# Cross attention: split maxima into rows of the Q tile, one product of 128 rows for two of the shifted scores

## The chip, the cores and the metric

One Trainium2 chip, one of its NeuronCores. The metric is the device time in microseconds of one execution of the whole program. The kernel is one decoder layer in a single launch, written with one instruction stream by hand for each engine (PE, DVE, ACT, POOL, and SP for most transfers) and semaphores between them.

## The reference

The layer takes `x` (4 batches, 512 positions, 128 features), a context of 77 positions a batch and its mask. Cut to what matters here:

```python
x = layernorm(x + causal_self_attention(x))        # 16 heads of 8, 4 key heads
x = layernorm(x + cross_attention(x, ctx, mask))   # below
x = layernorm(x + mixture_of_8_experts(x))

def cross_attention(query, ctx, mask):             # 16 heads of 8
    energy = einsum('nqhd,nkhd->nhqk', q, k)
    energy = where(mask == 0, -1e20, energy)
    attn = softmax(energy / sqrt(128), axis=-1)
    return einsum('nhqk,nkhd->nqhd', attn, v) @ W_out.T
```

## The kernel before, in words

**Units and slots.** Attention is cut into 32 units: units 0 to 15 are self attention (4 batches of 4 key heads), units 16 to 31 cross attention (4 batches of 4 groups of 4 heads). A unit passes through a pipeline of four slots, and every engine's stream is written slot by slot (`slot(it, k, ...)`, slot number 4 * it + k). In the slot that carries its number a unit is `new`: PE makes its scores (queries on partitions), DVE reduces them to the negative row maxima. One slot on it is `maxed`: PE transposes the maxima. Two slots on it is `now`: PE makes the scores again with the keys on partitions (`shifted`), with the maximum already subtracted in the product, and ACT takes the exponential. Three slots on it is `old`: PE multiplies with the values, ACT copies the result, PE transposes it and DVE divides by the sums (`norm`). A cross unit has four chunks (`c` = 0 to 3) in each of these steps; between the chunks of one unit the streams hold chunks of the others. The four slots of one batch carry its *tail* as well: output projection, residual, layer norm, and in the cross stage the routing to the experts.

**How a product of bf16 parts carries float32.** Queries and keys stand as three bf16 parts each; the 9 combinations of parts times 8 features fill 72 rows (`ROWS`) of the tiles `Q` and `K` or `K_cross`. Row 72 holds the mask's bias (times ones). For self attention rows 73 and 74 hold the maxima as two bf16 parts (times ones), written through a transfer. For cross attention (4 heads share one chunk row of PSUM, and each head has its own maxima), the maxima come in a second product: `mT_rows` has 8 rows (2 parts x 4 heads) of 512 maxima, ACT copies them from PSUM into one of two tiles (`max_rows`, in the old space of `mask_diff` and `ctxz`), and `head_rows` (in the space of `crest`) holds the 0/1 pattern that picks the two rows of head `c`. So a chunk of `shifted` was two products of 512 columns into the same bank, L598 and L600.

**What DVE does in a slot of the cross stage.** Four reduces (L1305), with steps of the tail between them; then, at the slot's end, the maxima as two bf16 parts, a cast (L1332) and a subtraction, "the split" (L1334), for which PE's transposes (L582) of the next slot wait; then `norm` of the old unit (L1136, L1147). In the tail's first slot DVE makes the residual (L1155) and the statistics (L1160, L1165), POOL makes `var_eps` and `rstd` (L1529, L1531), and in the second slot DVE normalises (`x_new`, L1173). In the third slot DVE picks the experts; `member` (L1200) is its last step, and PE's ranking (L674) waits for it.

**POOL in the self stage.** It masks the diagonal blocks of the exponentials, four times a slot (L1524), and PE's products with the values wait for these masks. Between the masks stand small jobs (`between_masks`): in slot 9 the zeros of `K_cross`, in slot 10 three memsets and in slot 11 two selects that build `head_rows`.

**SP** loads the Q tile of each unit (L424, 288 KB; a tile is free once the unit four places earlier has its last shifted product), the maxima's rows for self units (L451), and in slots 12 to 15 one quarter of `K_cross` each (L466), with the mask's row ahead of the first.

The engines take their instructions in order; what stands behind a waiting instruction waits with it. The lines before:

```python
def shifted(u, c):
    if c == 0 and u.cross:
        pe.wait_ge(heads_set, 1)
        pe.wait_ge(mT_out, u.count(1, 1))
    ...
        nc.tensor.matmul(bank[:, :], K_cross[:, u.cross_keys(c):u.cross_keys(c) + P],
                         Q[:, u.k, c, :], start=True, stop=False)
        last = nc.tensor.matmul(bank[:, :], head_rows[:, c, :], max_rows[u.off % 2][:, :], start=False, stop=True)
```

## Time and profile before

| what | value |
|---|---|
| median of 3 runs | 456.09 us (455.2 to 463.77) |
| the profiled execution | 457.48 us |
| its span, first to last instruction | 455.70 us |
| busy: PE, DVE, ACT, POOL | 384.6, 285.5, 253.1, 182.1 us |
| cross stage (units 16 to 31 in their four slots) | about 196 to 303 us of the span |
| granted TensorE clock, mean over the span | 0.928 |

The profile is of one execution. Times in its rows are microseconds from the span's start unless marked ns. A row of the timeline gives start, length, engine, line, operation, output <- input, shape, count, and in brackets how long the engine idled before it and who released it. In the chain of waits each piece is what the end of the program waited for at that time: an instruction, a transfer, or "issue", in which nothing that the profile shows was waited for. A product's record shows its whole latency; products overlap, so the spacing of their starts is what one costs in a row of them. The profile calls `K_cross`, which lies in the space of the early tiles, `early`.

### The profile page before, as it was taken

To read this page: it belongs to the slowest core of one execution; us is meant where nothing else is said; L and a number is where in the kernel's file an instruction comes from. 1 tells how busy PE (TensorE), PEld (TensorE's weight loads), DVE (VectorE), ACT (ScalarE), POOL (GpSimd) and SP (SyncE) were. 2 spreads that over 40 slices of the span, in tenths; PEclk is the share of its full clock that TensorE was granted. 3 is DMA by queue.
4 is the path that set the end of the run, shared out by engine and by line. 5 is a ranking of instruction groups with operands and counts; after the bars stand their busy time and mean duration, and the time that the engine had idled before them with its cause. 6 is when DMAs were issued, how large, how long until landed. Compare 5 with 4: busy or idle time off the path is not lost.

```text
span 455.7 us, 9911 instructions
## 1 busy us (share of the span) xinstructions
PE 384.6 (84%) x3001; PEld 222.3 (49%) x3002; DVE 285.5 (63%) x815; ACT 253.1 (56%) x511; POOL 182.1 (40%) x307
## 2 busy tenths in 40 slices
PE   8888999997999989988979989877698999999500
PEld 3544344443444444533535545445366877778400
DVE  6388667988888888763465686855763434334162
ACT  1103457775477576567667768664514655556314
POOL 3624433564653423232220105274731444444443
PEclk9989879999799999988999999997799999999955
DMA  5662126431112113012654212010112222221153
GB/s 202 200 183 68 36 57 188 127 102 33 51 61 91 50 49 95 31 29 73 177 121 131 58 52 77 26 36 25 53 47 61 59 63 61 64 64 35 35 184 92
DMA packets 30736, 36.94 MB, mean 81 GB/s; under 512 B 4685, under 2 KB 24285, under 8 KB 30573
## 3 DMA queue, kind: packets, MB, share of 16 engines
q1 hardware_dynamic: 20840, 24.17, 18.0%
q10 hardware_dynamic: 7589, 7.65, 6.2%
q0 software_dynamic: 2272, 4.69, 3.1%
q8 instruction: 19, 0.31, 0.3%
q14 instruction: 16, 0.13, 0.1%
HBM read 24.55 MB, written 11.77 MB: 80 GB/s over the span
## 4 chain that ended last, share of the span: by engine, by line
PE 58%; DVE 15%; ACT 7%; issue 7%; DMA 6%; POOL 5%; SPq 1%; ACTq 0%; POOLq 0%; DVEq 0%
PE ov L625 8%; PE sc L569 6%; DVE neg_max L1305 6%; PE mT L815 5%; PE st L605 5%; PE sc L800 4%; PE st L800 4%; DMA Q<-q_rows 3%; PE ov L618 3%; ACT probs L920 2%; PE tb L654 2%; PE sc L572 2%; PE oT L635 2%; PE st L598 1%; PE st L600 1%
## 5 line engine op out<-in xcount | busy, mean ns | idle before, releaser
L1305 DVE TENSOR_REDUCE neg_max<-sc 128x1 f32<-128x384 f32 (+4 forms) x240 | 137.2, 595 | 56.2 <-PE sc L572 33.6
L920 ACT ACTIVATE probs<-st 128x512 f32<-128x512 f32 (+1 forms) x176 | 93.9, 560 | 64.7 <-PE st L605 62.7
L1524 POOL TENSOR_SCALAR_AFFINE_SELECT probs<-probs 128x512 f32<-128x512 f32 x64 | 41.0, 642 | 87.5 <-ACT probs L920 86.8
L569 PE MATMUL sc<-K,Q 72*128 72x128 bf16 (+3 forms) x256 | 67.6, 315 | 9.6 <-DVE neg_max L1305 6.8
L605 PE MATMUL st<-Q,K 75*128 75x512 bf16 (+3 forms) x256 | 66.3, 312 | 5.3 <-ACT probs L920 4.1
L1622 POOL DMA_INDIRECT y_pairs<-probs,t_at x39 | 37.2, 953 | 58.3 <-ACT probs L1038 57.0
L625 PE MATMUL ov<-probs,v_unit 128*32 128x128 f32 (+3 forms) x512 | 48.3, 469 | 1.0 <-POOL probs L1524 1.0
L915 ACT ACTIVATE probs<-st 77x512 f32<-77x512 f32 x64 | 37.3, 592 | 18.3 <-PE st L600 17.8
L569 PEld LDWEIGHTS sc<-K,Q 72*128 72x128 bf16 x256 | 21.1, 99 | 52.5 <-DVE neg_max L1305 39.9
L572 PE MATMUL sc<-causal,ident_bf 128*128 128x128 bf16 (+2 forms) x176 | 44.5, 253 | 0.0
L1397 DVE COPY t_at<-early 128x2 uint32<-128x2 uint32 x39 | 7.0, 179 | 48.3 <-PE tb L792 48.3
L1028 ACT ACTIVATE probs<-sc 128x352 f32<-128x352 f32 x39 | 18.1, 463 | 32.2 <-PE st L800 32.2
L605 PEld LDWEIGHTS st<-Q,K 75*128 75x128 bf16 x256 | 22.6, 101 | 25.6 <-ACT probs L920 13.5
L1558 POOL DMA_INDIRECT x_sorted<-early,pair_row x32 | 31.3, 977 | 9.5 <-issue 9.2
L815 PE MATMUL mT<-wd_sb,probs 128*128 x234 | 32.7, 276 | 0.8 <-ACT probs L1038 0.7
L815 PEld LDWEIGHTS mT<-wd_sb,probs 128*128 128x128 f32 x234 | 29.2, 192 | 1.2 <-issue 1.2
L800 PE MATMUL sc<-w_hi,early 128*128 x78 | 24.6, 315 | 5.9 <-DVE probs L1403 3.4
L800 PE MATMUL st<-w_hi,early 128*128 x78 | 24.4, 313 | 0.0
L598 PE MATMUL st<-Q,early 128*128 128x512 bf16 x64 | 24.3, 380 | 0.0
L563 PEld LDWEIGHTS sc<-early,Q 128*128 128x128 bf16 x256 | 15.2, 99 | 18.0 <-DVE neg_max L1305 6.5
L1403 DVE TENSOR_TENSOR probs<-probs,st 128x352 f32<-128x352 f32 x39 | 20.3, 521 | 2.4 <-ACT probs L1028 1.5
L563 PE MATMUL sc<-early,Q 128*128 128x77 bf16 x256 | 19.9, 201 | 1.0 <-DMA Q<-q_rows 1.0
(243 smaller groups left out, 717.0 us busy)
## 6 DMA issues: line engine op xcount, KB each, us to landing
Q<-q_rows SPq DMA_DIRECT2D x32, 288.0 KB
early<-x_sorted SPq DMA_DIRECT2D x39, 65.0 KB, 1.8
probs<-y_pairs SPq DMA_DIRECT2D x8, 256.0 KB, 4.5
q_rows<-xparts SPq DMA_DIRECT2D x12, 128.0 KB, 2.4
early<-in_w_gate ACTq DMA_DIRECT2D x2, 748.0 KB, 4.7
early<-in_w_up ACTq DMA_DIRECT2D x2, 748.0 KB, 4.7
k_rows<-parts SPq DMA_DIRECT2D x3, 384.0 KB, 2.9
K<-k_rows SPq DMA_DIRECT2D x16, 72.0 KB
```

The costliest lines, as they stand in the source:

```text
L563: last = nc.tensor.matmul(bank[:, g * SK:(g + 1) * SK], Q[:, u.k, g, c * P:(c + 1) * P], K_cross[:, u.cross_keys(g):u.cross_keys(g) + SK], ...
L569: nc.tensor.matmul(bank[:, n * w:(n + 1) * w], Q[0:ROWS, u.k, g, i * P:(i + 1) * P], K[0:ROWS, u.k, 0:w], start=(n == 0), stop=False, skip ...
L572: last = nc.tensor.matmul(diag, ident_bf[:, :], causal[:, 0:len(heads), :], start=False, stop=True, skip_group_check=True)
L605: last = nc.tensor.matmul(bank[:, n * w:(n + 1) * w], K[0:ALL_ROWS, u.k, j * P:(j + 1) * P], Q[0:ALL_ROWS, u.k, g, j * P:S], start=True, s ...
L625: last = nc.tensor.matmul(ov[g * VW:(g + 1) * VW, n * P:S], v_unit[:, u.k, n, :], probs[:, u.off % 2, a:a + w], start=(n == 0), stop=(n == ...
L800: last = nc.tensor.matmul(bank[:, 0:I], t_xT[:, x.half, m * P:(m + 1) * P], wt[:, w, bass.ds(e * I + IS, I)], start=(m == 0 and wt is w_hi ...
L815: last = nc.tensor.matmul(yb[:, 0:D], t_hT[x.half][:, j * P:(j + 1) * P], wd_sb[:, bass.ds(e * HID_N + j, 1), :].rearrange("p a d -> p (a ...
L915: nc.scalar.activation(probs[0:SK, u.off % 2, c * S:(c + 1) * S], bank[0:SK, :], ACT.Exp, scale=float(D) ** -0.5).then_inc(p_ready, 1)
L920: nc.scalar.activation(probs[:, u.off % 2, a:a + w], bank[:, 0:w], ACT.Exp, scale=float(HD) ** -0.5).then_inc(p_ready, 1)
L1305: nc.vector.tensor_reduce(to, of, AX_X, ALU.max, negate=True).then_inc(s_used, 1)
L1524: pool.affine_select(out=diag, in_=diag, compare_op=ALU.is_ge, fill=0.0, base=0, pattern=[[0, G], [1, P]], channel_multiplier=-1).then_inc ...
L1622: pool.indirect_dma_start(y_pairs[:, :], bass.IndirectOffsetOnAxis(ap=t_at[:, x.n, 0:1], axis=0), t_y[:, x.n, :], None).then_inc(y_stored[ ...
```

## The change

The 8 rows of maxima go to rows 96 to 103 (`TURNED`) of the Q tile, and the 0/1 pattern goes to the same rows of `K_cross`, as constants. Then one product over 128 rows gives the shifted scores of a chunk.

- ACT's copy writes the 8 rows for head group 0 of the Q tile (`Q[96:104, k, 0, :]`). PE's transposes put them on partitions 96 to 103 of PSUM so that the partitions agree.
- DVE copies them on to the other three groups (8 partitions, 3 x 512 elements, one instruction for each cross unit) after a wait for ACT's copy; a new semaphore, `max_spread`, tells PE. PE waits for it ahead of the unit's second shifted chunk.
- PE's scores use rows 0 to 95 only, so that rows 96 to 103, which belong to maxima, stay out.
- POOL: the memsets and selects for `head_rows` go; eight selects of 1232 elements on 128 partitions write the ones into `K_cross` (two for each of its four quarters), after the masks j = 0, 1, 2 of slots 10 and 11 and j = 0, 1 of slot 12.
- SP: a quarter of `K_cross` is loaded only after POOL's ones are set; two quarters each in slots 14 and 15 in place of one each in slots 12 to 15.

```diff
+TURNED = 96
-        mT_rows = mT[0:2 * G, 0:S // 2].bitcast(BF16)
+        mT_rows = mT[TURNED:TURNED + 2 * G, 0:S // 2].bitcast(BF16)
...
 SP, units():
-                    if isinstance(it, int) and it == 3:
-                        if k == 0:
+                    if isinstance(it, int) and it == 3 and k > 1:
+                        if k == 2:
                             sp.wait_ge(c_stored, PARTS * PARTS * 16)
-                            sp.wait_ge(k_cross_zeroed, QT)
+                            sp.wait_ge(heads_set, 1)
...
-                        sp.dma_start(K_cross[0:ROWS, k * n:(k + 1) * n],
-                                     c_rows[k].rearrange("d r p g n -> (d r p) (g n)")).then_inc(k_cross_in, 16)
+                        for v in range(2 * (k - 2), 2 * (k - 1)):
+                            sp.dma_start(K_cross[0:ROWS, v * n:(v + 1) * n],
+                                         c_rows[v].rearrange("d r p g n -> (d r p) (g n)")).then_inc(k_cross_in, 16)
 PE, scores():
-                        last = nc.tensor.matmul(bank[:, g * SK:(g + 1) * SK], Q[:, u.k, g, c * P:(c + 1) * P],
-                                                K_cross[:, u.cross_keys(g):u.cross_keys(g) + SK], start=True, stop=True)
+                        last = nc.tensor.matmul(bank[:, g * SK:(g + 1) * SK], Q[0:TURNED, u.k, g, c * P:(c + 1) * P],
+                                                K_cross[0:TURNED, u.cross_keys(g):u.cross_keys(g) + SK], start=True, stop=True)
 PE, shifted():
+                if c == 1 and u.cross:
+                    pe.wait_ge(max_spread, u.count(1, 1 - UNITS))
...
-                    nc.tensor.matmul(bank[:, :], K_cross[:, u.cross_keys(c):u.cross_keys(c) + P],
-                                     Q[:, u.k, c, :], start=True, stop=False)
-                    last = nc.tensor.matmul(bank[:, :], head_rows[:, c, :], max_rows[u.off % 2][:, :], start=False, stop=True)
+                    last = nc.tensor.matmul(bank[:, :], K_cross[:, u.cross_keys(c):u.cross_keys(c) + P],
+                                            Q[:, u.k, c, :], start=True, stop=True)
 ACT, slot():
-                            nc.scalar.copy(max_rows[maxed.off % 2][0:2 * G, :], mT_rows).then_inc(mT_out, 1)
+                            nc.scalar.copy(Q[TURNED:TURNED + 2 * G, maxed.k, 0, :], mT_rows).then_inc(mT_out, 1)
 DVE, slot(), after the reduces and ahead of the cast and the split:
+                if maxed.exists and maxed.cross:
+                    dve.wait_ge(mT_out, maxed.count(1, 1))
+                    turned = Q[TURNED:TURNED + 2 * G, maxed.k, :, :]
+                    nc.vector.tensor_copy(turned[:, 1:G, :], turned[:, 0:1, :].to_broadcast([2 * G, G - 1, S])).then_inc(max_spread, 1)
 POOL, between_masks():
-                    pool.memset((crest, mask_diff, ctxz)[j][:, 0:S // 2], 0.0).then_inc(const_0, 1)
...
-                    pool.affine_select(out=head_rows[:, :, :], in_=head_rows[:, :, :], compare_op=ALU.not_equal, fill=1.0, base=-j * G,
-                                       pattern=[[-1, G], [0, P]], channel_multiplier=1).then_inc((const_0, heads_set)[j], 1)
+                piece = 3 * (n - (2 * BODY + 2)) + j
+                if 2 * BODY + 2 <= n <= 2 * BODY + 4 and j < 3 and piece < 2 * KV:
+                    a, v = piece // KV, piece % KV
...
+                    of_v = K_cross[:, v * G * B * SK:(v + 1) * G * B * SK].rearrange("p (g n) -> p g n", g=G)
+                    pool.affine_select(out=of_v, in_=of_v, compare_op=ALU.not_equal, fill=1.0, base=-(TURNED + a * G),
+                                       pattern=[[-1, G], [0, B * SK]], channel_multiplier=1).then_inc(
+                                           heads_set if piece == 2 * KV - 1 else const_0, 1)
```

On PE, from the projection of a middle batch (`tb<-wout_sb`) to the transposes of the maxima and the values of that slot (`sc` scores, `st` shifted scores, `mT` maxima turned, `ov` values), before:

```order
L654 MATMUL tb<-wout_sb,attnT 128x128 x4
L563 MATMUL sc<-early,Q 128x77 x4
L598 MATMUL st<-Q,early 128x512
L600 MATMUL st<-mask_diff,crest 128x512
L582 MATMUL mT<-ident_bf,max_parts 8x128 x4
L618 MATMUL ov<-probs,v_unit 32x512 x4
L563 MATMUL sc<-early,Q 128x77 x4
L598 MATMUL st<-Q,early 128x512
L600 MATMUL st<-mask_diff,crest 128x512
```

and now:

```order
L655 MATMUL tb<-wout_sb,attnT 128x128 x4
L563 MATMUL sc<-early,Q 128x77 x4
L600 MATMUL st<-Q,early 128x512
L582 MATMUL mT<-ident_bf,max_parts 8x128 x4
L619 MATMUL ov<-probs,v_unit 32x512 x4
L563 MATMUL sc<-early,Q 128x77 x4
L600 MATMUL st<-Q,early 128x512
```

One product a chunk is gone; nothing else on PE changes its place.

On DVE, from the statistics in a tail's first slot to the first pair of normalised rows, before:

```order
L1165 BN_AGGR mean_var<-stats 128x2 x4
L1332 CAST max_parts<-neg_max 128x16
L1334 TENSOR_TENSOR max_parts<-neg_max,max_parts 128x16
L1136 RECIPROCAL recip<-oT 128x16
L1147 TENSOR_TENSOR attn<-oT,recip 128x4x32
L1305 TENSOR_REDUCE neg_max<-sc 128x4
L1173 TENSOR_SCALAR x_new<-z,mean_var,rstd 128x128 x2
```

and now:

```order
L1166 BN_AGGR mean_var<-stats 128x2 x4
L1330 COPY Q<-Q 8x1536
L1337 CAST max_parts<-neg_max 128x16
L1339 TENSOR_TENSOR max_parts<-neg_max,max_parts 128x16
L1137 RECIPROCAL recip<-oT 128x16
L1148 TENSOR_TENSOR attn<-oT,recip 128x4x32
L1306 TENSOR_REDUCE neg_max<-sc 128x4
L1174 TENSOR_SCALAR x_new<-z,mean_var,rstd 128x128 x2
```

The copy stands between the statistics and the cast, ahead of everything else at the slot's end; the same holds in each of the 16 slots.

On POOL, the masks of slot 10 (`probs`) with the jobs between them, before:

```order
L1524 AFFINE_SELECT probs<-probs 128x4x128
L1580 MEMSET crest 128x256
L1524 AFFINE_SELECT probs<-probs 128x4x128
L1580 MEMSET mask_diff 128x256
L1524 AFFINE_SELECT probs<-probs 128x4x128
L1580 MEMSET ctxz 128x256
L1524 AFFINE_SELECT probs<-probs 128x512
```

and now:

```order
L1529 AFFINE_SELECT probs<-probs 128x4x128
L1590 AFFINE_SELECT early<-early 128x1232
L1529 AFFINE_SELECT probs<-probs 128x4x128
L1590 AFFINE_SELECT early<-early 128x1232
L1529 AFFINE_SELECT probs<-probs 128x4x128
L1590 AFFINE_SELECT early<-early 128x1232
L1529 AFFINE_SELECT probs<-probs 128x512
```

Each memset of 256 elements has become a select of 1232; slot 11 is the same, where two selects of 512 stood after the first two masks and nothing after the third.

## Rows read from the trace of the kernel before

**Rows 1.** The page, part 4: shares of the chain by engine.

```profile
PE 58%; DVE 15%; ACT 7%; issue 7%; DMA 6%; POOL 5%; SPq 1%; ACTq 0%; POOLq 0%; DVEq 0%
```

**Rows 2.** Stretches: from:to, length, busy PE, PEld, DVE, ACT, POOL, PE clock, DMA.

```profile
248.99:271.22 22.23, 19.49 (x190) 10.97 (x190) 16.73 (x76) 16.58 (x32) 2.15 (x6) 1.00 0.20 55
...
293.46:303.00 9.54, 9.54 (x66) 4.54 (x66) 4.34 (x19) 7.18 (x14) 5.04 (x6) 1.00 0.07 22
```

**Rows 3.** Groups by line and shape: busy us, mean ns; idle us before, releasers.

```profile
L600 PE MATMUL st<-mask_diff,crest 128*128 128x512 bf16 x32 | 12.1, 379 | 0.0
...
L569 PEld LDWEIGHTS sc<-K,Q 72*128 72x128 bf16 x256 | 21.1, 99 | 52.5 <-DVE neg_max L1305 39.9 <-issue 9.2 <-DMA K<-k_rows 0.6
...
L563 PEld LDWEIGHTS sc<-early,Q 128*128 128x128 bf16 x256 | 15.2, 99 | 18.0 <-DVE neg_max L1305 6.5 <-issue 5.4 <-DMA Q<-q_rows 1.8
```

**Rows 4.** Chain by line: 216:303, 216:226.7, 226.7:249, 249:271.3 (like 271.3:293.5), 293.5:303.

```profile
by line: PE ov L618 14.2%; DMA Q<-q_rows 11.8%; PE st L598 7.8%; PE st L600 7.5%; PE sc L563 6.0%; PE tb L654 5.3%; issue 4.9%; DVE neg_max L1305 4.7%; DVE x_new L1173 3.9%; POOL rstd L1531 3.6%; PE mT L582 3.5%; ACT probs L915 3.4%; PE tb 
by line: DMA Q<-q_rows 52.3%; PE ov L618 8.6%; PE st L600 6.2%; PE st L598 6.0%; PE sc L563 5.6%; ACT probs L915 5.6%; PE tb L648 5.5%; ACT attnT L959 4.5%; PE st L605 3.8%; PE tb L654 3.5%; PE mT L582 2.4%; issue 1.2%
by line: DMA Q<-q_rows 21.1%; PE ov L618 12.2%; PE sc L563 8.0%; PE st L600 7.9%; PE st L598 7.7%; issue 7.0%; PE tb L654 6.9%; DVE x_new L1173 5.1%; POOL rstd L1531 4.7%; PE mT L582 4.1%; PE tb L661 3.0%; ACT xparts L963 2.7%; ACT attnT L9
by line: PE ov L618 12.3%; DVE neg_max L1305 8.1%; PE tb L654 6.9%; PE sc L563 6.3%; PE st L600 5.9%; PE st L598 5.8%; issue 5.8%; ACT probs L915 5.3%; DVE x_new L1173 5.0%; POOL rstd L1531 4.7%; PE tb L667 4.4%; PE mT L582 3.5%; DVE stats 
by line: PE ov L618 33.7%; PE st L598 18.9%; PE st L600 15.9%; PE tb L654 12.2%; PE oT L635 9.2%; PE tb L661 4.6%; PE tb L667 3.3%; PE mT L582 2.8%
```

**Rows 5.** The chain's pieces in order of time: start, length, what.

```profile
236.31 0.39 PE mT L582 x4
...
238.88 4.71 DMA Q<-q_rows
...
260.07 0.26 PE mT L582 x3
...
265.57 0.20 DVE member L1200
```

**Rows 6.** Timeline of DVE at 230, 256 and 259.

```profile
230.47 0.48 DVE L1305 TENSOR_REDUCE neg_max<-sc 128x4 f32<-128x308 f32 x1 [0.19 <-PE sc L563]
...
255.70 0.60 DVE L1173 TENSOR_SCALAR x_new<-z,mean_var,rstd 128x128 f32<-128x128 f32 x2 [0.44 <-POOL rstd L1531]
...
258.82 0.18 DVE L1334 TENSOR_TENSOR max_parts<-neg_max,max_parts 128x16 bf16<-128x16 f32 x1
```

**Rows 7.** DVE by line (ns min/median/max); the last from the groups by shape.

```profile
L1237 DVE CAST pair_row<-pair_row_f x4: 172/172/172, 267.0 to 324.2; 128x8 uint32<-128x8 f32 x4
...
L1099 DVE CAST parts<-early x1: 427/427/427, 15.1 to 15.1; 128x512 bf16<-128x512 f32 x1
...
L1398 DVE COPY early<-tb x39: 278/283/286, 341.3 to 422.9; 128x256 bf16<-128x256 bf16 x39
...
L1305 DVE TENSOR_REDUCE neg_max<-sc 128x1 f32<-128x512 f32 x64 | 41.6, 687 | 12.6 <-PE sc L572 12.6
```

**Rows 8.** POOL's selects by line, its fourth mask of slot 10, PE's last values.

```profile
L1583 POOL TENSOR_SCALAR_AFFINE_SELECT crest<-crest x2: 634/636/639, 148.2 to 151.3; 128x512 bf16<-128x512 bf16 x2
...
L1493 POOL TENSOR_SCALAR_AFFINE_SELECT up_to<-up_to x1: 275/275/275, 22.3 to 22.3; 1x64 f32<-1x64 f32 x1
...
142.79 0.63 POOL L1524 TENSOR_SCALAR_AFFINE_SELECT probs<-probs 128x512 f32<-128x512 f32 x1
...
143.47 0.86 PE L625 MATMUL ov<-probs,v_unit 128*32 128x256 f32 x16
```

**Rows 9.** Timeline of POOL and DVE in the self stage, at 116.

```profile
115.64 0.64 POOL L1524 TENSOR_SCALAR_AFFINE_SELECT probs<-probs 128x512 f32<-128x512 f32 x1
115.85 1.38 DVE L1173 TENSOR_SCALAR x_new<-z,mean_var,rstd 128x128 f32<-128x128 f32 x2
```

**Rows 10.** SP's last load of `K_cross`; PE's cross scores by line (first to last start).

```profile
180.46 0.42 SPq L466 DMA_DIRECT2D early<-c_rows  x1
...
L563 PE MATMUL sc<-early,Q x256: 195/199/266, 195.8 to 291.2; 128*128 128x77 bf16 x128
```

15 lines of the change are left out of this document (6 added, 9 removed).

## The prediction

> **What bounds the kernel now.** I read the profile in this order: the shares of the chain of waits, the stretches of the cross stage, the chain by line in each stretch, the chain's single pieces, and then the rows that price the new instructions.
>
> PE holds 58% of the chain that ended last, DVE 15%, ACT 7% [rows 1]. The change works in the cross stage, where units 16 to 31 run (216 to 303 us), and a little in the self stage. In one middle batch of the cross stage (248.99 to 271.22) PE is busy 19.5 of 22.2 us, but DVE 16.7 and ACT 16.6 as well; in the last stretch PE is busy all of 9.54 us, DVE 4.34. The granted clock is 1.00 in all of it [rows 2], so no term below touches it.
>
> So PE leads, but the two others are not far behind, and the chain changes engine several times in each batch. The removed product (L600) shows 379 ns a record [rows 3], but products overlap; what one is worth is its piece of the chain, 0.21 to 0.23 us. There are 64 of them, 13.7 us if all stood in line. Only 7.5% of the 87 us are on the chain: 6.5 us, 30 pieces [rows 4]. That is the most that the removal can give.
>
> **The change part by part.**
>
> *PE: 64 products and their 64 weight loads go.* The loads run beside products. By stretch the chain holds three pieces of L600 up to 226.7, eight up to 249, six in each of the two middle batches, seven at the end [rows 4]. Scores on 96 rows in place of 128: weight loads of 72 rows and of 128 rows both take 99 ns [rows 3], so nothing.
>
> *ACT's copy* of 8 rows keeps shape and place; only its target changes. Nothing.
>
> *DVE: 16 copies of 8x1536 bf16 come in,* each at the end of a slot's reduces, ahead of the cast and the split of the next unit's maxima, ahead of `norm`, and so ahead of the next slot's reduces. No row shows this copy. One-source rows from SBUF: 8 elements 0.172 us, 512 elements 0.427, so 0.51 ns an element and 0.95 us for 1536; from PSUM with 2 bytes on both sides 256 elements 0.283, so 0.45 ns and 0.86 us. A reduce takes 0.687 for 512, 1.02 ns an element, which would be 1.74 us: the upper bound, since no row is slower than that without POOL in its way. If the gains of the first two rows combined, 0.25 ns an element would give 0.56, the lower bound [rows 7]. I take 0.70, between that and the 2-byte row.
>
> The Trainium skill ("VectorE: DVE Perf Modes", section "The perf-mode tier table (the rule you actually need)") has 2-byte copies within SBUF run at four elements a cycle, 693 ns for 2048; an estimate from it is 0.56 us for this copy, the lower bound. By that the sum below would end at 454.9 in place of 455.8. The 0.427 us row is what two a cycle would give; no row here shows four.
>
> The copy waits for ACT's copy of the same unit. Behind it on DVE stand the cast and the split, for which PE's transposes wait one slot later. ACT copies after its second exp of a slot and DVE comes to the wait after its fourth reduce, so I cost the wait itself at nothing and the copy's length in full. PE's second shifted product of the next slot waits for it too; it comes with or after the transposes' own wait, so it is not counted twice.
>
> *Up to 226.7:* three pieces go, 0.64 us.
>
> *226.7 to the transfer at 238.88.* Two pieces ahead of the reduce at 230.47 go, but DVE idled only 0.19 there before PE released it [rows 6], so 0.19. Then the chain runs through DVE into the transposes at 236.31 [rows 5], and the copy stands right in that place: +0.70. Two more pieces, 0.43. Together +0.08.
>
> *The Q load of 4.71 us* [rows 5] keeps its length, so the four products of the slot beside it give nothing. In the slot behind it four go (0.85), but ACT's four exps, two copies and the attention copy then bind; I count 0.65. Sum up to 249: -0.64 + 0.08 - 0.65 = -1.2.
>
> *Two middle batches.* The chain meets the end of a DVE slot three times.
> First, ahead of `x_new`: DVE had 0.44 us to spare there, waiting for POOL's rstd [rows 6]. With 0.21 gained on PE and 0.70 added, it is late by 0.05. If POOL's small operations behind the statistics must wait until the copy is through (as a DVE pair waited for a POOL mask at 115.85 [rows 9]), rstd itself is 0.5 late.
> Second, ahead of PE's transposes at 260.07: the split ends at 259.0, 1.07 us early [rows 5, 6]. PE comes 0.64 earlier through three lost pieces, DVE 0.70 later through the copy. The transposes end up between 0.28 earlier (first case) and 0.17 later (second).
> Third, ahead of `member` at 265.57, on which PE's ranking waits: no slack, +0.70; two lost pieces behind it give 0.42 back.
> So a batch comes out between 0 and +0.45; I take +0.25, twice: +0.5.
>
> *The last stretch* could give 1.5 us (seven pieces), but the normalised rows come through POOL's rstd, which PE does not hasten: between -0.8 and -0.1, I take -0.4.
>
> *POOL: in slots 10 to 12 eight selects of 1232 elements replace three memsets and two selects of 512.* A select takes 0.636 us for 512 elements and 0.275 for 64, so 1.22 us for 1232 [rows 8]. Those after the first two masks of a slot fit into POOL's waits. The one after the third mask of slots 10 and 11 does not: the fourth mask stood at 142.79 to 143.42, PE's last values need it about 0.5 us after 143.47 [rows 8]. It would now end near 144.4, so PE loses about 0.4 us, twice: +0.8. From below nothing (a later wait may swallow it), from above 2.0, since DVE's casts can be held too.
>
> *SP: the loads of the keys move* from four slots into two. The last was issued at 180.46, and the first cross scores stand at 195.8 [rows 10]; one more issue of half a microsecond is covered by 15 us. If that cover were gone it would cost that issue and one transfer.
>
> **Sum.** +0.8 - 1.2 + 0.5 - 0.4 = -0.3. The profiled execution took 457.48 (455.70 of span and 1.78 around it), so 457.2 for such a one. It lies 1.39 above the median of the runs, 456.09, so the forecast is 455.8: no change that can be measured.
>
> **Rivals.**
> *All of PE's pieces count.* The copies hide, ACT and DVE give way, and the 6.5 us go: 456.1 - 6.5 + 0.8 = 450.4. For it: PE's busy share and the last stretch. Against it: DVE's 0.19 and 0.44 us of slack [rows 6].
>
> *DVE takes one element a step.* Then a copy is 1.74 us and decides at the end of every slot. Up to 249 the sum is -0.2; in each middle batch `x_new` comes 1.6 late, the transposes after it 2.3, and the third meeting adds 1.74 - 0.42: +3.6 a batch; the last stretch +1.0. That makes 456.1 + 0.8 - 0.2 + 7.2 + 1.0 = 464.9, slower by 1.9%. It turns from gain to loss once the copy is above some 0.75 us. For it: reduces do run so. Against it: both copy rows [rows 7].
>
> *POOL holds the copy.* A two-source or one-source DVE instruction in SBUF stretches while POOL works: at 115.85 a pair of `x_new` took 1.38 us beside a mask and its successor, where 0.60 is usual [rows 6, 9]. In the first slot of each tail POOL's variance and rstd start at the very moment at which the copy would. If POOL is first, the copy starts after rstd and 1.15 us of DVE's work follow it: `x_new` 1.55 late, a batch +1.5, the last stretch +0.3, in all 456.1 + 0.8 - 1.2 + 3.0 + 0.3 = 459.0. Against it: DVE's next instruction stands without a wait, POOL's waits for a semaphore.
> The Trainium skill ("SBUF — State Buffer", section "Who interferes with whom") describes this as a lock: a DVE copy that uses both ports and a POOL instruction exclude each other for the whole instruction, whoever starts first. The stretched pair agrees with it.
>
> **How the numbers follow.** Forecast 0.64, all pieces 0.13, one element a step 0.08, POOL first 0.15. The forecast's own terms span 454.0 (copy 0.56, POOL nothing) to 458.8 (copy 0.95, POOL 2.0). With POOL's case and some of both others the range is 452.0 to 460.0; the ends of the first two rivals, some 0.2, stay outside. About 2% (9.1 us) can be told from no change: beyond 465.2 lies about half of the slow rival, with some unnamed loss 0.07; below 447 hardly anything, since even all pieces give 450.4: 0.04; the rest, 0.89, within.
>
> **What would show it.** In the changed profile the copy (8x1536 on DVE, 16 times) should take 0.56 to 0.95 us, PE's busy time in 216 to 303 should fall by some 13 us while the stretch shortens by about 1; the wait of PE's transposes for the split should grow; the third stretch's `member` should come 0.3 to 0.9 us later after the statistics; values in slots 11 and 12 should wait for a mask. The forecast is wrong if the stretch loses over 4 us, if the copy takes over 1.2 us, or if POOL's selects cost the self stage over 2 us.

## The result and the profile after

The changed kernel took 464.02 us (median of four, 461.93 to 468.14) against 456.04, a ratio of 1.018 with an interval of 1.012 to 1.024; on another chip, in a later group, 1.0115 (1.0045 to 1.0186). It is slower by one to two per cent. The forecast was 455.8 with a range of 452 to 460, so the forecast missed, on the slow side. Single executions of one kernel lie up to 2.5% apart (452.82 to 464.06 us for the kernel before on one chip), so the ratios leave out those more than 1.5% above a kernel's fastest, and each has its 95% interval.

The profiled execution took 463.20 us, with a span of 461.34, so 5.6 us more of span than the one before. The chain by engine (the page, part 4), to be compared with [rows 1]:

```profile
PE 49%; DVE 20%; issue 9%; POOL 7%; DMA 7%; ACT 5%; SPq 1%; ACTq 0%; POOLq 0%; DVEq 0%
```

PE lost nine points of the chain and DVE won five. The cross stage falls into batches from one output projection (`L655`) to the next. Three of them after, as stretches (from:to, length, busy PE, PEld, DVE, ACT, POOL, granted clock, DMA share, GB/s):

```profile
226.86:250.32 23.46, 18.37 (x162) 10.17 (x165) 17.51 (x51) 15.98 (x30) 3.23 (x7) 0.85 0.46 115
250.32:275.23 24.91, 18.10 (x170) 10.53 (x173) 20.52 (x78) 16.75 (x32) 2.07 (x6) 0.93 0.17 52
275.23:300.50 25.27, 19.12 (x166) 11.15 (x169) 20.35 (x79) 16.76 (x32) 9.79 (x13) 0.86 0.18 54
```

Before, each was 22.2 to 22.3 us long, PE was busy in 19.49 of the middle one and the clock stood at 1.00 [rows 2, 4]. Now DVE is busier than PE in two of the three, and the clock is at 0.85 to 0.93: part of each batch ran at the lower of its two levels (1.00 is 2.4 GHz, 0.50 is 1.2). The chain by line of the second and third batch, against the fourth line of [rows 4]:

```profile
by line: PE ov L619 14.6%; DVE Q L1330 11.5%; issue 9.4%; DVE neg_max L1306 9.3%; PE sc L563 5.5%; PE st L600 5.4%; ACT probs L916 4.8%; PE tb L655 4.6%; PE mT L582 4.3%; DVE x_new L1174 4.1%; PE tb L668 4.0%; DVE stats L1161 3.1%; PE tb L6
by line: DVE Q L1330 15.1%; PE ov L619 14.9%; DVE neg_max L1306 8.8%; issue 8.3%; PE sc L563 6.6%; PE st L600 5.8%; PE tb L655 4.6%; DVE x_new L1174 4.5%; PE mT L582 4.2%; PE tb L668 3.9%; PE tb L649 3.4%; DVE stats L1161 3.1%; PE tb L662 2
```

`L1330` is the new copy: 11.5% of 24.91 us is three copies, 15.1% of 25.27 is all four of that batch. The new rows by form (busy us, mean ns, idle before):

```profile
L600 PE MATMUL st<-Q,early 128*128 128x512 bf16 x53 | 22.3, 426 | 4.9 <-DVE Q L1330 4.9
...
L1330 DVE COPY Q<-Q 8x1536 bf16<-8x1536 bf16 x16 | 15.2, 949 | 0.5
...
L1590 POOL TENSOR_SCALAR_AFFINE_SELECT early<-early 128x1232 bf16<-128x1232 bf16 x8 | 9.9, 1244 | 0.0
```

A copy takes 0.949 us. DVE idled 0.5 us ahead of all sixteen together, so it hardly waits for ScalarE's copy. PE waits 4.9 us in all for DVE's copies ahead of the second shifted products.

What happens at `member`, in the chain's pieces of the second batch (compare 265.57 in [rows 5]):

```profile
265.55 0.55 DVE top_i L1191 x4
...
266.42 0.95 DVE Q L1330
...
267.61 0.17 DVE max_parts L1339
...
268.44 0.20 DVE member L1201
...
268.69 0.19 PE tb L675
...
270.18 1.71 PE ov L619 x5
```

`member` stands 18.12 us behind the batch's start (268.44 - 250.32); before it was 16.58 (265.57 - 248.99). PE's timeline at the same place (in brackets the idle time before):

```profile
265.15 0.38 PE L600 MATMUL st<-Q,early 128*128 128x512 bf16 x1
268.69 0.19 PE L675 MATMUL tb<-member,earlier 128*128 128x32 bf16 x1 [3.16 <-DVE member L1201]
```

and the stretch behind it:

```profile
268.69:271.90 3.21, 3.21 (x24) 1.07 (x25) 2.24 (x9) 1.17 (x2) 0.00 (x0) 0.53 0.02 5
```

DVE is 1.5 us later and PE, with less to do, 0.2 earlier, so PE stood idle for 3.16 us, where it was 1.41 before; behind that the mean clock is 0.53, and five products of `ov` that take 0.86 us elsewhere in this execution take 1.71. The same happens at 293.78 in the third batch.

### The profile page after: what moved, and what is told of

It reads as the page before. It is cut to its first block, busy times and chain, and to the rows that moved or that the text cites. A ratio compares the mean times of both kernels' runs of the same rounds, so it can differ in the third digit from the quotient of the medians.

```text
span 461.3 us, 9797 instructions
## 1 busy us (share of the span) xinstructions
PE 378.1 (82%) x2910; PEld 220.3 (48%) x2938; DVE 302.2 (65%) x831; ACT 254.3 (55%) x511; POOL 189.6 (41%) x310
## 4 chain that ended last, share of the span: by engine, by line
PE 49%; DVE 20%; issue 9%; POOL 7%; DMA 7%; ACT 5%; SPq 1%; ACTq 0%; POOLq 0%; DVEq 0%
DVE neg_max L1306 7%; PE ov L626 6%; PE mT L816 5%; PE sc L569 5%; PE st L606 4%; PE sc L801 4%; PE st L801 4%; PE ov L619 3%; DVE Q L1330 2%; ACT probs L921 2%; DMA Q<-q_rows 2%; POOL probs L1529 2%; DVE x_new L1174 2%; POOL early L1590 2%; PE st L600 1%
## 5 line engine op out<-in xcount | busy, mean ns | idle before, releaser
L921 ACT ACTIVATE probs<-st 128x512 f32<-128x512 f32 (+1 forms) x176 | 93.9, 560 | 64.2 <-PE st L606 62.2
L569 PE MATMUL sc<-K,Q 72*128 72x128 bf16 (+3 forms) x256 | 66.6, 311 | 9.6 <-DVE neg_max L1306 7.9
L1529 POOL TENSOR_SCALAR_AFFINE_SELECT probs<-probs 128x512 f32<-128x512 f32 x64 | 41.1, 643 | 80.1 <-ACT probs L921 79.5
L626 PE MATMUL ov<-probs,v_unit 128*32 128x128 f32 (+3 forms) x512 | 46.9, 455 | 1.8 <-POOL probs L1529 1.7
L572 PE MATMUL sc<-causal,ident_bf 128*128 128x128 bf16 (+2 forms) x163 | 39.1, 240 | 0.0
L600 PE MATMUL st<-Q,early 128*128 128x512 bf16 x53 | 22.3, 426 | 4.9 <-DVE Q L1330 4.9
L563 PEld LDWEIGHTS sc<-early,Q 96*128 96x128 bf16 x256 | 15.6, 103 | 19.6 <-issue 7.8
L801 PE MATMUL st<-w_hi,early 128*128 x78 | 24.4, 313 | 0.0
L563 PE MATMUL sc<-early,Q 96*128 96x77 bf16 x256 | 21.1, 209 | 2.4 <-DMA Q<-q_rows 1.7
L619 PE MATMUL ov<-probs,v_unit 128*32 128x512 f32 x128 | 22.7, 715 | 0.0
```

The costliest lines, as they stand in the source:

```text
L563: last = nc.tensor.matmul(bank[:, g * SK:(g + 1) * SK], Q[0:TURNED, u.k, g, c * P:(c + 1) * P], K_cross[0:TURNED, u.cross_keys(g):u.cross_ ...
L569: nc.tensor.matmul(bank[:, n * w:(n + 1) * w], Q[0:ROWS, u.k, g, i * P:(i + 1) * P], K[0:ROWS, u.k, 0:w], start=(n == 0), stop=False, skip ...
L572: last = nc.tensor.matmul(diag, ident_bf[:, :], causal[:, 0:len(heads), :], start=False, stop=True, skip_group_check=True)
L626: last = nc.tensor.matmul(ov[g * VW:(g + 1) * VW, n * P:S], v_unit[:, u.k, n, :], probs[:, u.off % 2, a:a + w], start=(n == 0), stop=(n == ...
L801: last = nc.tensor.matmul(bank[:, 0:I], t_xT[:, x.half, m * P:(m + 1) * P], wt[:, w, bass.ds(e * I + IS, I)], start=(m == 0 and wt is w_hi ...
L921: nc.scalar.activation(probs[:, u.off % 2, a:a + w], bank[:, 0:w], ACT.Exp, scale=float(HD) ** -0.5).then_inc(p_ready, 1)
```

## The experiments

At the start two theories stood against each other: the *clock theory* (the loss is the lower level of the clock, because PE has less to do and waits longer) and the *copy theory* (the loss is the copies' time on the chain). POOL's selects in slots 10 to 12 were a third suspect.

All profiles are compared by two stretches, cut at the starts of DVE's split (`L1339` after, `L1334` before): from unit 24's to unit 31's, seven slots in which no load of Q is waited for, and from unit 19's to unit 31's.

| kernel | ratio to before | 24 to 31, us | clock | 19 to 31, us | clock |
|---|---|---|---|---|---|
| before, first profile | | 37.9 | 1.00 | 65.7 | 1.00 |
| before, second (e15) | 0.998 (0.993-1.003) | 37.9 | 1.00 | 66.2 | 1.00 |
| after, first | 1.018 (1.012-1.024) | 44.2 | 0.88 | 73.1 | 0.88 |
| after, second (e14) | 1.0115 (1.0045-1.0186) | 42.8 | 0.92 | 72.0 | 0.91 |
| e1 product twice | 1.020 (1.015-1.026) | 43.1 | 0.96 | 74.1 | 0.93 |
| e2 copy as words | 1.010 (1.004-1.016) | 43.6 | 0.88 | 72.0 | 0.91 |
| e3 before, with copy | 1.011 (1.003-1.018) | 41.2 | 1.00 | 71.7 | 0.95 |
| e4 before, one product | 0.988 (0.982-0.995) | 36.0 | 1.00 | 63.8 | 0.95 |
| e5, e17 copy early | 1.010 (1.003-1.017), 1.003 (0.999-1.007) | 41.2, 41.1 | 0.96 | 68.6, 68.5 | 0.95 |
| e6, e16 selects elsewhere | 1.024 (1.014-1.033), 1.012 (1.006-1.018) | 44.2, 41.9 | 0.88, 0.96 | 73.1, 70.9 | 0.88, 0.93 |
| e7 product not waiting | 1.011 (1.003-1.019) | 42.8 | 0.92 | 71.9 | 0.91 |
| e8 fed while waiting | 1.014 (1.007-1.021) | 40.6 | 1.00 | 69.1 | 0.98 |
| e12, e18 early, selects elsewhere | 1.000 (0.994-1.006), 1.004 (1.000-1.008) | 41.0, 41.1 | 0.96 | 68.0, 68.5 | 0.95 |
| e13 DMA from unit 24 | 0.999 (0.995-1.003) | 36.0 | 1.00 | 64.2 | 0.95 |

Every ratio is to executions of the kernel before on the same chip in the same group. The groups differ (medians of the kernel before from 454.03 to 459.13 us), so an expected time, which was stated with 456 and 464 in mind, is judged by ratio and stretch and not by microseconds alone.

**e1, the product twice.**

```
-    last = nc.tensor.matmul(bank[:, :], K_cross[...], Q[:, u.k, c, :], start=True, stop=True)
+    for _ in range(2):
+        last = nc.tensor.matmul(bank[:, :], K_cross[...], Q[:, u.k, c, :], start=True, stop=True)
```

> The changed kernel, with each shifted product of the cross stage issued twice into the same bank; the first result is overwritten. PE has the 64 products more that the change took away; copy, its two waits and POOL's selects stay. Clock theory (the loss of the changed kernel is the granted clock, 0.88 in 216 to 303 us where it was 1.00, because PE has less to do and waits longer): the clock of that stretch goes back to 0.98 or more and the time to 456 to 459 us, though PE does more. Copy theory (the loss is the length of 16 copies of 0.95 us on the chain): the copies stay on the chain, the 64 products come on top, 464 to 468 us.

468.08 us, ratio 1.020: the clock theory in its plain form fell. With PE's work restored the clock of 24 to 31 rose from 0.88 or 0.92 to 0.96, but the stretch stayed at 43.1. PE's waits ahead of its rankings in the second and third batch went from 3.16 us to 2.51 and 2.58 only.

**e2, the copy as words.**

```
+    words = turned.bitcast(F32)
+    nc.vector.tensor_copy(words[:, 1:G, :], words[:, 0:1, :].to_broadcast([2 * G, G - 1, S // 2]))
```

> The changed kernel, with VectorE's copy written as 8x768 words of 4 bytes in place of 8x1536 of 2 bytes: the same bytes. If the engine moves as many elements a step as before, the copy takes about 0.55 us in place of 0.95. Copy theory: ten of the sixteen copies are on the chain, so 10 x 0.4 = 4 us less, 459 to 461 us. Clock theory: the shorter wait counts once itself and once through the clock, if PE then stays at the upper level: 456 to 461 us, with the clock of 216 to 303 us saying which part it is. If neither holds, 463 to 465.

The copies by line and form:

```profile
L1331 DVE COPY Q<-Q x16: 948/949/950, 210.7 to 299.2; 8x768 f32<-8x768 f32 x16
```

Half as many elements took the same 949 ns, so the run says nothing of a shorter copy; its 462.63 us, 1.010, has an interval that overlaps the changed kernel's.

**e3, the kernel before with the copy.**

```
+    if maxed.exists and maxed.cross:
+        dve.wait_ge(mT_out, maxed.count(1, 1))
+        nc.vector.tensor_copy(K[96:96 + 2 * G, 0:G - 1, :], max_rows[maxed.off % 2][0:2 * G, :].unsqueeze(1).to_broadcast([2 * G, G - 1, S]))
```

> The kernel before, with the 16 copies of VectorE added at the same place behind the same wait for ScalarE's copy, but written to rows that nobody reads, so PE does not wait for them and keeps its second product. Copy theory: VectorE's copies cost by themselves what was lost, 461 to 465 us at a clock of 1.00. Clock theory: PE stays fed, the clock of 216 to 303 us stays at 0.98 or more, and the copies cost what delays VectorE's own chain, 456 to 460 us.

**e4, the kernel before with one product.**

```
-    nc.tensor.matmul(bank[:, :], K_cross[...], Q[:, u.k, c, :], start=True, stop=False)
-    last = nc.tensor.matmul(bank[:, :], head_rows[:, c, :], max_rows[u.off % 2][:, :], start=False, stop=True)
+    last = nc.tensor.matmul(bank[:, :], K_cross[...], Q[:, u.k, c, :], start=True, stop=True)
```

> The kernel before without its second shifted product (the maxima are not taken off in the cross stage), and nothing in its place: no copy, no new wait, no select. Copy theory: up to the 6.5 us of chain that the products held are gained, 450 to 455 us at a clock near 1.00. Clock theory: with PE less fed the clock of 216 to 303 us falls in some stretches even here (0.85 to 0.97), and of the gain little or nothing is left, 454 to 461 us.

The stretch of 24 to 31 in e3:

```profile
256.70:297.86 41.16, 33.41 (x320) 18.67 (x320) 35.59 (x137) 28.61 (x55) 10.93 (x18) 1.00 0.18 56
```

and in e4:

```profile
254.97:290.94 35.97, 28.35 (x294) 16.59 (x293) 28.73 (x130) 27.16 (x55) 12.19 (x19) 1.00 0.23 65
```

Both stand at the upper level, so these are prices without the clock: seven copies (6.6 us) cost 3.2 us of the stretch (41.16 - 37.92), and the removed products alone give back 1.9 (37.9 - 36.0). In the whole, e3 (463.61 us) is 1.1% slower and e4 (454.66 us) 1.2% faster than the kernel before, which took 459.13 in that group. From 456 those would be 461 and 451: the low end of the copy theory's range for e3 and inside it for e4, so the removal does about what it was counted for. The clock theory was right of one thing: e4's clock falls to 0.95 in 19 to 31 with no copy at all. Its lower level lies at 233.95 to 240.78 us and begins in a wait of PE of 2.54 us for the normalised rows; in both profiles of the kernel before that wait is 2.1 us, and the clock stays at 1.00.

**e5, the copy early.**

```
 for c in range(steps):
+    if c == (2 if k == 2 else 3) and maxed.exists and maxed.cross:
+        dve.wait_ge(mT_out, maxed.count(1, 1))
+        turned = Q[TURNED:TURNED + 2 * G, maxed.k, :, :]
+        nc.vector.tensor_copy(turned[:, 1:G, :], turned[:, 0:1, :].to_broadcast([2 * G, G - 1, S])).then_inc(max_spread, 1)
```

The same lines behind the last reduce go.

> The changed kernel, with VectorE's copy ahead of the fourth reduce of its slot (in the third slot of a batch ahead of the third) in place of behind the last one. ScalarE's rows are there by then or about 0.4 us later, and VectorE idles 0.4 to 1.3 us ahead of these reduces anyway. Place theory (what costs is that the copy stands between the last reduce and the split, member and the next slot's reduces, and that PE's second product waits for it): most of the copies go off the chain, PE's wait for them goes, 456 to 460 us. Length theory (VectorE has no room for 15 us more of work, wherever it stands): 462 to 465. Clock theory: as the place theory, if PE's waits of 3.2 us ahead of its ranking fall below 2 us, and only with the clock of 226 to 292 us at 0.95 or more.

Units 19 to 31 took 68.6 us in place of 73.1 and 72.0, and the total 459.47 us, 1.010. PE at its ranking in the second batch:

```profile
264.44 0.21 PE L675 MATMUL tb<-member,earlier 128*128 128x32 bf16 x1 [2.24 <-DVE member L1201]
```

The wait is 2.24 us in place of 3.16, and the clock still fell at it (24 to 31 at 0.96); behind the next one, 2.31 us in the third batch, it did not. So the earlier place saves time, and a part of that is clock; e16 to e18 below separate the two.

**e6, the selects elsewhere.**

```
-    piece = 3 * (n - (2 * BODY + 2)) + j
-    if 2 * BODY + 2 <= n <= 2 * BODY + 4 and j < 3 and piece < 2 * KV:
+    at = [(n_at, j_at) for n_at in (10, 11) for j_at in (0, 1, 3)] + [(13, 0), (13, 1)]
+    if (n, j) in at:
+        piece = at.index((n, j))
```

> The changed kernel, with the eight selects of GpSimd at other places: three in each of slots 10 and 11 (behind the first, second and last mask), none in slot 12, two in slot 13. In slot 12 the two selects stood beside VectorE's x_new, two instructions of which took 1.28 us in place of 0.68. If the selects cost the self stage 2 us as the start of unit 12 suggests (12.2 us after that of unit 11 before, 14.3 with the product twice, 15.1 after): 461 to 463 us, units 11 to 12 in 12.2 to 13 us. If that delay is the clock's alone (it was low for 3.4 us there): unchanged, 463 to 465, and the delay stays.

The splits of units 11 and 12 came 12.2 us apart as before, and the total was still 465.55 us, 1.024 (1.014 to 1.033): a miss. In the changed kernel the selects do hold DVE in slot 12. Its timeline there, POOL's first:

```profile
158.65 1.24 POOL L1590 TENSOR_SCALAR_AFFINE_SELECT early<-early 128x1232 bf16<-128x1232 bf16 x1
...
160.43 1.24 POOL L1590 TENSOR_SCALAR_AFFINE_SELECT early<-early 128x1232 bf16<-128x1232 bf16 x1
```

```profile
158.19 1.78 DVE L1174 TENSOR_SCALAR x_new<-z,mean_var,rstd 128x128 f32<-128x128 f32 x2
...
160.84 1.16 DVE L1174 TENSOR_SCALAR x_new<-z,mean_var,rstd 128x128 f32<-128x128 f32 x2
```

Two pairs of `x_new` take 1.78 and 1.16 us, where they took 0.84 and 0.62 in this slot of the kernel before and a pair 0.60 in [rows 6]. With the selects there, the splits of units 11 and 12 are 14.2 us apart in four profiles at full clock and 15.1 to 15.3 in four others, where the clock fell. Without selects in slot 12 they are 12.2 us apart in six profiles at full clock, but 14.5 in six others where the clock fell, the second profile of the kernel before (e15) among them: the 2.0 us are a price at full clock only. And what is saved there is not there any more at unit 19. Without the selects in slot 12 the clock falls somewhere around 199 to 221 us, in all twelve such profiles; in e6's repetition:

```profile
210.90:221.10 10.20, 9.53 (x61) 3.49 (x62) 3.42 (x8) 5.17 (x10) 3.65 (x8) 0.50 0.38 114
```

In the kernel before as well:

```profile
202.00:208.80 6.80, 6.54 (x45) 2.47 (x41) 2.28 (x7) 3.38 (x6) 1.81 (x5) 0.50 0.32 91
```

and with the selects in slot 12 it does not, in any of eight profiles; in the second one of the changed kernel:

```profile
199.00:220.00 21.00, 15.79 (x167) 7.34 (x167) 11.40 (x30) 15.13 (x30) 7.18 (x16) 1.00 0.42 121
```

From unit 11 to 19 the two profiles of the kernel before take 72.7 and 74.2 us, those of the changed kernel 75.9 and 73.1, those with the selects elsewhere 75.1 and 76.8. Why the one fall comes in place of the other was not tried and stays open.

**e7, the product that doesn't wait.**

```
-    nc.vector.tensor_copy(turned[:, 1:G, :], turned[:, 0:1, :].to_broadcast(...)).then_inc(max_spread, 1)
+    nc.vector.tensor_copy(K[TURNED:TURNED + 2 * G, 0:G - 1, :], turned[:, 0:1, :].to_broadcast(...)).then_inc(max_spread, 1)
-    if c == 1 and u.cross:
-        pe.wait_ge(max_spread, u.count(1, 1 - UNITS))
```

> The changed kernel, but VectorE copies the rows to a place nobody reads, and PE's second product doesn't wait for the copy (the maxima are taken off for the first of the four heads only). The copies keep length and place. Wait theory (PE's wait of 5 us in all ahead of the second product is what the change adds beyond the copy): 459 to 461 us. If the copy's place on VectorE is the cause and PE would wait elsewhere instead: 463 to 465.

Its 459.39 us lies in the wait theory's range, but the kernel before took 454.03 in that group. The ratio, 1.011, can't tell it from the changed kernel's second measurement, 1.0115, and the stretch of 24 to 31 is that kernel's to a tenth of a microsecond, first e14, then e7:

```profile
252.47:295.30 42.83, 31.01 (x288) 18.26 (x293) 35.72 (x137) 29.50 (x55) 10.80 (x18) 0.92 0.16 52
```

```profile
250.11:292.87 42.76, 30.35 (x288) 18.12 (x294) 35.73 (x136) 29.09 (x55) 10.83 (x18) 0.92 0.17 50
```

So PE's wait for the copy costs nothing of its own: in these stretches e14's PE waits 2.7 us for the copy, and e7's waits 3.5 us for the split a moment later, at the transposes.

**e8, fed while waiting.**

```
+    for _ in range(8):
+        nc.tensor.matmul(mT[0:64, :], ident_bf[:, 0:64], causal[:, :, :].rearrange("p g k -> p (g k)"), start=True, stop=True)
     rank_pairs(last_tail.n)
```

> The changed kernel, with eight products of 512 columns that nobody reads on PE ahead of each of its four rankings, where it waits 3.2 us for member (1.7 us of work at full clock). Clock theory: PE stays at the upper level behind these waits (the lower level began at 268.9 and 292.8 us, inside or right behind them), and the stretch of 226 to 300 us gets 3 to 5 us shorter: 459 to 461 us. If the lower level is only a sign of waiting and costs little, or doesn't depend on these waits: 463 to 465.

The stretch of 24 to 31:

```profile
251.54:292.16 40.62, 31.83 (x304) 18.49 (x309) 35.37 (x137) 29.43 (x56) 11.05 (x18) 1.00 0.17 53
```

Work that nobody reads, put into the wait ahead of the rankings, holds the clock at 1.00 and makes the stretch 2.2 to 3.6 us shorter (42.8 and 44.2 less 40.6). The clock theory is right of this part. In the total, 460.54 us and 1.014 (1.007 to 1.021), no gain can be told: behind unit 31's split this profile needs 165.8 us to the span's end, where the two of the changed kernel need 160.7 and 162.8.

**e9 to e11: three mended, the spread by DMA, the kernel before fed.** e9 joins the early copy, the selects elsewhere and unread products (eight ahead of each ranking, three ahead of each transpose of the normalised rows); e10 has a DMA in place of DVE's copy, for which PE's second product then waits; e11 is the kernel before with e9's unread products.

```
+    if maxed.exists and maxed.cross:
+        sp.wait_ge(mT_out, maxed.count(1, 1))
+        turned = Q[TURNED:TURNED + 2 * G, maxed.k, :, :]
+        sp.dma_start(turned[:, 1:G, :], turned[:, 0:1, :].to_broadcast([2 * G, G - 1, S])).then_inc(max_in[maxed.k], 16)
```

> The changed kernel with three things mended together: the copy early as in the run with the copy early, the selects as in the run with the selects elsewhere, and products that nobody reads where PE waits longest (eight ahead of each ranking, three ahead of each transpose of the normalised rows in the second slot of a batch). Theory now: three separate losses, the selects beside x_new in slot 12 (2 us, 3.5 with the clock), the copy's place (4.5 us with its part of the clock), and the clock behind PE's waits (up to 4). Then units 11 to 15 take 42 us, units 19 to 31 take 65 to 67 us at a clock of 0.97 or more, and the time is 452 to 456, as the kernel before or a little under it. If the copies have a price of their own wherever they stand: units 19 to 31 stay above 68 us and the time is 457 to 460.

> As the run with three things mended, but the three groups are written by a DMA that SyncE issues behind ScalarE's copy, and VectorE copies nothing. If VectorE's time is what the change lacks: units 19 to 31 in 63 to 66 us, 450 to 455 us. If the transfer lands later than PE's second product wants it (about 2.2 to 3.2 us behind ScalarE's copy; transfers of the profile take 1.8 us and more, and 4.7 where a load of Q is in the queue): PE waits for it in most slots, units 19 to 31 in 68 to 75 us, 457 to 465 us.

> The kernel before with the same unread products as in the two other runs of this group (eight ahead of each ranking, three ahead of each transpose). In its profile the clock of 226 to 292 us was 1.00 without them and PE waited 1.4 us ahead of a ranking, so they should gain nothing and cost at most what doesn't fit into the waits, 4 x 0.3 us: 455 to 458 us. If they gain 2 us or more, the kernel before loses to the clock as well in most of its executions, and a gain of the mended kernel isn't the change's.

In this order: 462.07 (1.012, 1.008 to 1.016), 462.37 (1.011, 1.005 to 1.017) and 463.52 us (1.009, 1.005 to 1.014). e9 missed its 452 to 456, though its units 19 to 31 took the expected 66.8. e11, which was expected at 455 to 458, shows one reason: the unread products alone make the kernel before slower by 0.9%. Feeding PE is a probe, not a remedy. e10's units 24 to 31 took 36.4 us, but 11 to 19 took 78.5: early in the cross stage PE waits for the transfers of the rows, 5.6 us in three waits.

**e12 to e15: two mended, DMA where it has room, both kernels again.** e12 is e5 and e6 together. e13 is e12 with e10's DMA for units 24 to 31 only.

> The changed kernel with the copy early and the selects elsewhere, and no unread products. The two losses that are cured without PE's help: units 11 to 15 in 42 us at the upper level of the clock (44 to 45 if it falls there), units 19 to 31 in 66 to 69 us, and none of the 3 to 8 us that the unread products seem to cost behind unit 31 (160 to 163 us there). If the losses add up as the stretches say (8 us less 4.5 less 2 to 3.5): 455 to 458 us, no difference from the kernel before. If the run with three mended was slow for another reason than its unread products: 460 to 463.

> As the run with copy early and selects elsewhere, but from unit 24 on the groups are spread by a DMA of SyncE (as in the run by DMA, where the steps of these units took 21.2 us for four units where the kernel before took 22.2), and VectorE's copy stays for units 16 to 23, where SyncE's queue is full. If VectorE's time is what is short in the middle batches: units 24 to 31 in 36 to 37 us (37.9 before, 44.2 changed), 450 to 456 us, which would be faster than both. If the transfers land too late without the unread products: units 24 to 31 in 39 us or more, 457 or more.

> The changed kernel once more, on the chip of this group, for a second profile and a narrower interval. If the fall of the clock behind PE's waits belongs to the change: the lower level again right behind the rankings of the second and third batch, units 19 to 31 in 72 to 74 us, ratio 1.013 to 1.024. If it was this one profile's: units 19 to 31 in 67 to 70 us.

> The kernel before once more, for a second profile. If its clock of 1.00 in 226 to 292 us belongs to it: units 19 to 31 in 65 to 67 us again, and no lower level behind its rankings. If the clock falls there in its executions too: 68 us or more, and a part of the loss isn't the change's.

e12: 460.00 us, 1.000 (0.994 to 1.006). The second profiles say whose the clock is. PE's ranking in e14:

```profile
264.72 0.19 PE L675 MATMUL tb<-member,earlier 128*128 128x32 bf16 x1 [3.16 <-DVE member L1201]
```

with the stretch behind it:

```profile
264.72:268.00 3.28, 3.28 (x28) 1.31 (x29) 2.58 (x10) 1.75 (x3) 0.21 (x1) 0.65 0.02 5
```

The same ranking in e15:

```profile
267.98 0.19 PE L674 MATMUL tb<-member,earlier 128*128 128x32 bf16 x1 [1.42 <-DVE member L1200]
```

and e15's stretch of 24 to 31:

```profile
256.36:294.29 37.93, 32.80 (x318) 18.52 (x322) 29.07 (x130) 28.52 (x54) 11.97 (x19) 1.00 0.20 62
```

In each of its two profiles the changed kernel has the wait of 3.16 us twice and the lower level at it both times; the kernel before has 1.4 us twice and none: this fall belongs to the change. It is not seen in the spans of these two profiles, 458.1 us for e14 and 458.2 for e15: e14 is 3.7 us earlier at unit 11's split, ahead of any copy, and 5.8 us longer from unit 19 to 31. Single spans are not enough to price the change. e13's stretch of 24 to 31, with no copy on DVE:

```profile
253.66:289.67 36.01, 27.57 (x288) 16.71 (x293) 28.75 (x130) 28.25 (x54) 12.27 (x19) 1.00 0.24 64
```

36.0 us, e4's value: without the copy the change keeps all of its 1.9 us there. Its total, 455.92 us and 0.999 (0.995 to 1.003), is the lowest of the changed forms, beside e12's 1.000, and can't be told from the kernel before; units 16 to 23 still have DVE's copies.

**e16 to e18: the mends apart and together, on one chip.**

> The kernel with the selects elsewhere once more (copy at its place of the change), on one chip with the two below. Its first run gained 3.5 us in units 11 to 15 and nothing in the total, 1.014 to 1.033 times the kernel before. If the selects cost what the stage shows, 2 us: a ratio of 1.006 to 1.012. If the time that they free is lost again further on: 1.012 to 1.024, as the changed kernel.

> The kernel with the copy early once more (selects at their place of the change). If the copy's place is the larger loss: a ratio of 1.003 to 1.010, units 19 to 31 in 68 to 69 us, no lower level behind the ranking of the second batch or only 3.4 us of it. If only both mends together help: 1.010 to 1.018.

> Copy early and selects elsewhere once more, beside the two kernels with one mend each. If the two losses add: 0.997 to 1.004, below both by what the other loses there. If its ratio of 1.000 was the chip's: 1.006 to 1.012.

Selects elsewhere 1.012 (1.006 to 1.018), copy early 1.003 (0.999 to 1.007), both 1.004 (1.000 to 1.008). The early copy is what pays; moving the selects adds nothing that can be told.

e16 shows more. Its cross stage is the changed kernel's, copy at the slot's end included, and PE waits 3.16 and 3.17 us ahead of the rankings of the second and third batch. But the clock fell at the first of them only. The second, and the stretch behind it:

```profile
294.17 0.19 PE L675 MATMUL tb<-member,earlier 128*128 128x32 bf16 x1 [3.17 <-DVE member L1201]
...
294.17:297.40 3.23, 3.23 (x39) 1.98 (x40) 3.13 (x11) 2.48 (x6) 0.02 (x1) 1.00 0.00 0
```

So the wait's length alone does not decide it. Of twelve such waits of 3.15 to 3.17 us (the changed kernel twice, e2, e6, e7, e16), eleven have the lower level begin in them or within 1.2 us behind them. With the copy early it is four of eight waits of 2.23 to 2.31 us (e5, e12, e17, e18). What decides was not found.

The batch without a fall gives the price of the change at the upper level, with no unread products. The second and third batch, from projection to projection, of e16 and then of e17:

```profile
251.12:275.78 24.66, 17.74 (x171) 10.37 (x174) 20.49 (x78) 16.64 (x32) 2.08 (x6) 0.93 0.17 53
275.78:299.21 23.43, 16.31 (x166) 9.84 (x169) 20.45 (x80) 16.64 (x32) 9.81 (x13) 1.00 0.17 58
...
247.84:272.14 24.30, 17.71 (x171) 10.15 (x174) 20.36 (x76) 16.52 (x32) 2.12 (x6) 0.93 0.18 53
272.14:295.14 23.00, 16.23 (x166) 9.65 (x169) 20.91 (x80) 16.51 (x32) 9.81 (x13) 1.00 0.20 60
```

At the clock of 1.00 a batch takes 23.4 us with the copy behind the last reduce (both batches of e8 as well) and 22.9 to 23.1 with it early (e5, e9, e12, e17, e18), where the kernel before takes 22.2. The earlier place is worth 0.4 us a batch; the rest of its gain is that the clock falls less often. Without DVE's copy (e13's third batch) it is 21.0, as in e4, and with the copies added to the kernel before (e3) 23.9.

## Why the prediction was wrong

**The sum of a batch.** For a middle batch, from projection to projection, the runs give the terms one by one, all at the clock of 1.00: 22.2 us before; 1.2 less for the products (e4); 1.7 more for four copies (e3), which makes 22.7; measured with both 23.4 (e8, e16's third batch), so 0.7 is not separated. That is +1.2 a batch where the forecast had +0.25. The lower level adds 1.0 to 1.9 more (24.4 to 25.3 us in the two profiles of the changed kernel). In two batches: +0.5 forecast, +2.4 at the upper level, +4.7 and +5.7 measured. The stretches from unit 24 to 31 show the same order with a somewhat larger loss, as the change also moves the splits at which they are cut: unit 31's comes 1.5 us later against the next projection, unit 24's 0.9 against the one ahead of it.

**PE's products.** Right in size: at most 6.5 us, of which the forecast spent a part; e4 gained 1.2% (0.5 to 1.8), about 5.3 us.

**The copy's length** was taken as 0.70, between 0.56 and the 0.95 that the one-source row of 512 elements gave [rows 7]. It is 0.949: the row was right, the middle value had nothing behind it. The prediction's own turning point from gain to loss, 0.75 us, lay below it. The Trainium skill ("VectorE: DVE Perf Modes", section "What auto-detection actually checks") has a second condition beside the tier table: for a single source, two ports are used only where the outermost dimensions of source and target, those of one element left out, are both even or equal. By the code the target can be read as one run of 1536 elements and the source as three repetitions of 512. 949 ns for 1536 elements of 2 bytes and 949 for 768 of 4 agree with one port in both; that this is the reason is not shown, as a form with an even outermost dimension wasn't tried.

**The copy's place** was counted in three meetings a batch, one in full and two with slack (0.44 us and 1.07 us). The chain holds three, then four copies a batch. With 0.949 in place of 0.70 the forecast's own meetings would give 0.30 at `x_new`, 0.18 at the transposes and 0.53 at `member`, about +0.7 a batch (an estimate from [rows 5, 6] and the copy's length). So half of the miss at the upper level is the copy's length. The slack was real for one delay, but the copies of a batch follow each other: from the end of the statistics to the end of the next slot's split DVE needs 6.44 us in the second batch where it needed 4.89, about two copies less the 0.44 us. Where the other 0.5 us a batch goes was not traced. `member` came 1.54 us later in its batch; 0.3 to 0.9 was forecast.

**The clock.** "The granted clock is 1.00 in all of it, so no term below touches it" is the step that failed most: a term put at nothing that took 2.3 to 3.3 us of two batches. It was a fact of the kernel before, and the prediction worked out both halves of what ended it: PE earlier at the ranking, `member` later. It never added them to the wait, which went from 1.41 to 3.16 us (1.54 later and 0.21 earlier). The lower level came at eleven of twelve such waits and at none of four of 1.4 us, and not where unread products filled the wait (e8). The Trainium skill ("TensorE: Matmul & The Clock Gate", section "HAM oscillation — how this bites in real kernels") tells of waits between tiles behind which every tile starts at the lower level. This case's traces agree for those eleven; the twelfth wait, e16's 3.17 us, had the clock at 1.00 behind it, and there the measurement decides.

**The waits.** DVE's wait for ScalarE's copy costs nothing, as forecast (0.5 us in sixteen copies). PE's wait for the copy was "not counted twice": e7 shows that this was right.

**POOL's selects** were put at +0.8 (0 to 2.0) for masks in slots 10 and 11. Units 10 and 11 came 11.5 us apart in place of 10.8, near that. The larger delay, 2.0 us at full clock, came in slot 12, and 1.5 of it are the two pairs of `x_new` beside the selects; [rows 9] had shown such a pair and was used for a rival only. In the total none of it shows (e6, e16, e18).

**The rivals.** POOL never held the copy (sixteen copies between 948 and 949 ns), nor the copy POOL: in the second batch `var_eps` starts 0.06 us behind the copy's start. One element a step did not come (1.74 us); its 464.9 is near the result, but through a copy that doesn't exist. That all of PE's pieces count was near what the removal gives alone (e4), but the copies do not hide. A rival in which the clock falls was missing.

**The last stretch** (-0.4) fits: from the last of these projections to the next ranking PE needs 12.37 and 12.14 us (after, e14) where it needed 12.72 and 12.73. And one of the forecast's own signs of being wrong came: the cross stage lost more than 4 us (5.8 to 7.4 from unit 19 to 31).

## What to carry to other kernels

Work moved from the leading engine to the second one is paid there: price it with a run that adds it alone (here 1.7 us a batch) before counting what the first engine saves (1.2). An earlier place, where the engine idles anyway, gave back 0.4 of it; a transfer gave back all of it, in the batches whose queue had room. Take a new instruction's length from the nearest row and not from a hope below it. Where one engine comes earlier and its releaser later, add the two to the length of the wait, and read from rows what PE's clock did behind waits of that length. A loss seen in one stage need not show in the total: cut both kernels at the same instruction and follow the difference from cut to cut, and choose a cut that the change does not itself move.
